# Cross-attention of a two-layer block: value products in groups of four slots, queries made and sent earlier, cell weights loaded one sequence later

### Which function is being tuned?

```python
def xattn(x1, x2, wq, wk, wv, wo, bo):       # x1: 32 x 100 x 128, x2: 32 x 1444 x 128, 16 heads of 8
    q = (x1 @ wq.T).reshape(b, n, HEADS, HEAD_DIM).transpose(0, 2, 1, 3)
    k = (x2 @ wk.T).reshape(b, m, HEADS, HEAD_DIM).transpose(0, 2, 1, 3)
    v = (x2 @ wv.T).reshape(b, m, HEADS, HEAD_DIM).transpose(0, 2, 1, 3)
    dots = jnp.einsum('bhnd,bhmd->bhnm', q, k) * SCALE
    attn = jax.nn.softmax(dots, axis=-1)
    out = jnp.einsum('bhnm,bhmd->bhnd', attn, v)
    return out.transpose(0, 2, 1, 3).reshape(b, n, DIM) @ wo.T + bo

x = x + tanh(g_xattn[0]) * xattn(layernorm(x), ctx_1024, ...)
x = x + tanh(g_ffn[0])   * cell_ffn(layernorm(x), ...)
x = x + tanh(g_xattn[1]) * masked_xattn(layernorm(x), ctx_1024, mask, ...)
x = x + tanh(g_ffn[1])   * moe_ffn(layernorm(x), ...)
```

### What was edited?

Four things. The value products are made after each fourth slot instead of each second, eight tiles in one go, and the buffers of probabilities go from four to eight. The steps of a query (statistics, normalized tokens, transpose, product, split) are at slots 5 to 20 instead of 24 to 37 (in the half turn ahead of layer 1 at slots 29 to 44), the list `order` and GpSimd's order follow. The DMA queue writes and reads the queries ahead of the keys; in the first turn it writes queries and keys, then reads queries and keys. The weights of the following block are loaded one turn later.

```diff
--- before.py
+++ after.py
@@ -438,7 +438,7 @@
         max_parts = sb("max_parts", [S, XH, len(COLS)])
         top, rest = sb("top", [S, XH]), sb("rest", [S, 2, XH])
         parts = sb("parts", [S, PAIRS, 3, 2], BF16)
-        probs = [sb(f"probs{r}", [P, 4 * S]) for r in range(4)]
+        probs = [sb(f"probs{r}", [P, 4 * S]) for r in range(8)]
         oT = sb("oT", [P, 4 * S])
         rden, o_n, o_nT = sb("rden", [S, XH]), sb("o_n", [S, D]), sb("o_nT", [D, S])
         bo = None if masked else sb("bo", [S, D])
@@ -470,7 +470,7 @@
             prep_copy = {s + 1: m for m, s in enumerate(SPACED)}
             high = {SPACED[3 + j] + 2: j for j in range(3)}
             middle = {SPACED[3 + j] + 3: j for j in range(3)}
-            norm, normalized, xn, xn_copy, q, split = (HALF + k for k in (0, 3, 6, 7, 10, 11))
+            norm, normalized, xn, xn_copy, q, split = 5, 8, 15, 16, 17, 18
 
 
 
@@ -480,8 +480,8 @@
         order = [] if masked else [("xn", lo), ("q", lo)]
         order += [("xn", lo + 1), ("q", lo + 1), ("place", lo, 0)]
         for b in range(lo, hi):
-            order += [(w, b - 1) for w in ("turned", "back", "product") if b > lo] + [("place", b, 1)]
-            order += [(w, b + 2) for w in ("xn", "q") if b + 2 < hi]
+            order += [(w, b - 1) for w in ("turned", "back", "product") if b > lo]
+            order += [(w, b + 2) for w in ("xn", "q") if b + 2 < hi] + [("place", b, 1)]
             order += [("place", b + 1, 0)] if b + 1 < hi else []
         order += [] if masked else [("mask", hi)]
         order += [(w, hi - 1) for w in ("turned", "back", "product")]
@@ -504,15 +504,16 @@
         def runs(b):
             return b >= lo
 
-        TWO_SLOTS = SLOTS // 2
+        GROUP = 4
+        VALUES = SLOTS // GROUP
 
         def values_at(b, s):
 
-            if s % 2 == 0:
+            if s % GROUP != 1:
                 return []
             if s == 1:
-                return [(b - 1, TWO_SLOTS - 1)] if b > lo else []
-            return [(b, (s - 3) // 2)]
+                return [(b - 1, VALUES - 1)] if b > lo else []
+            return [(b, (s - GROUP - 1) // GROUP)]
 
         SUMS = 1
 
@@ -543,6 +544,10 @@
 
             return b + 2 < hi and (b >= lo or layer == 1)
 
+        def ask_slot(b, s):
+
+            return s if b >= lo else s - HALF
+
         def stacks(b):
 
             return b + 2 < PREPARED and (b >= lo or layer == 0)
@@ -558,8 +563,9 @@
                 if not masked:
                     sp.dma_start(bo[:, :], A["L0_xattn_bo"].partition_broadcast(S)).then_inc(first_in, 16)
 
-                def stack_k(n):
-                    xs.write_k(sp, n, k_parts)
+                def stack_k(n, written):
+                    if not written:
+                        xs.write_k(sp, n, k_parts)
                     sp.wait_ge(xs.k_written[n % 3], (n // 3 + 1) * WRITES)
                     xs.read_k(sp, n, slice(0, PAIRS), xs.k_in[n % 3])
 
@@ -567,10 +573,15 @@
                     if b + 3 < PREPARED and stacks(b):
                         sp.wait_ge(xs.prep_out, (b + 2) * PREP + 3)
                         xs.load_ctx(sp, A, b + 3)
+                    first = b == -1
+                    if first:
+                        xs.write_q(sp, 1)
+                        xs.write_k(sp, 1, k_parts)
+                        xs.read_q(sp, 1)
+                    elif b + 2 < hi:
+                        xs.stack_q(sp, b + 2)
                     if stacks(b):
-                        stack_k(b + 2)
-                    if b + 2 < hi:
-                        xs.stack_q(sp, b + 2)
+                        stack_k(b + 2, written=first)
 
                 def stack_first_k():
 
@@ -591,7 +602,7 @@
                     xs.load_ctx(sp, A, lo + 2)
                 for b in range(lo - 1, hi):
                     turn(b)
-                    if b == lo:
+                    if b == lo + 1:
                         following.load(sp, A)
 
             @block.gpsimd
@@ -614,10 +625,10 @@
                     low(0)
                     low(1)
                 for b in range(lo - 1, hi):
+                    if asks(b):
+                        root(b + 2)
                     if prepares(b):
                         low(b + 2)
-                    if asks(b):
-                        root(b + 2)
                 if layer == 0:
                     following.first_root(nc, pool)
                 else:
@@ -713,16 +724,17 @@
 
                 def values(n, w):
 
-                    f, ch, pair0 = of_slot(2 * w)
-                    pe.wait_ge(xs.exp_out, n * SLOTS + 2 * w + 2)
+                    pe.wait_ge(xs.exp_out, n * SLOTS + GROUP * (w + 1))
                     if w == 0:
                         after(pe, xs.o_out, n)
-                    for tile in range(4):
-                        pair, t = pair0 + tile, tile % 2
-                        mm = nc.tensor.matmul(o_ps[32 * tile:32 * tile + 2 * (XD + 1), f * 2 * S:(f + 1) * 2 * S],
-                                              v[n % 3][:, ch, 2 * pair:2 * pair + 2, :].rearrange("k h d -> k (h d)"),
-                                              probs[(2 * w + tile // 2) % 4][:, t * 2 * S:(t + 1) * 2 * S],
-                                              start=(ch == 0 and f == 0), stop=(ch == CH - 1), skip_group_check=True)
+                    for i in range(GROUP * w, GROUP * (w + 1), 2):
+                        f, ch, pair0 = of_slot(i)
+                        for tile in range(4):
+                            pair, t = pair0 + tile, tile % 2
+                            mm = nc.tensor.matmul(o_ps[32 * tile:32 * tile + 2 * (XD + 1), f * 2 * S:(f + 1) * 2 * S],
+                                                  v[n % 3][:, ch, 2 * pair:2 * pair + 2, :].rearrange("k h d -> k (h d)"),
+                                                  probs[(i + tile // 2) % (2 * GROUP)][:, t * 2 * S:(t + 1) * 2 * S],
+                                                  start=(ch == 0 and f == 0), stop=(ch == CH - 1), skip_group_check=True)
                     mm.then_inc(xs.pv_mm, 1)
 
                 def out_transpose(n):
@@ -758,9 +770,9 @@
                         if prepares(b) and s in Slots.prep:
                             prep(b + 2, Slots.prep[s])
                         if asks(b):
-                            if s == Slots.xn:
+                            if ask_slot(b, s) == Slots.xn:
                                 xn_transpose(b + 2)
-                            if s == Slots.q:
+                            if ask_slot(b, s) == Slots.q:
                                 q_product(b + 2)
                         if placed_at(b, s):
                             turn_parts(*placed_at(b, s))
@@ -787,7 +799,7 @@
                     pe.wait_ge(xs.ones_in, 48)
                 for b in range(lo - 1, hi):
                     turn(b)
-                values(hi - 1, TWO_SLOTS - 1)
+                values(hi - 1, VALUES - 1)
                 out_transpose(hi - 1)
                 out_back(hi - 1)
                 out_product(hi - 1)
@@ -807,7 +819,7 @@
                         ins = nc.scalar.copy(k_parts[:, 0, c0:c0 + w], bank[:, 0:w])
                     else:
                         if m == 6 and n > 2:
-                            act.wait_ge(xs.pv_mm, (n - 2) * TWO_SLOTS)
+                            act.wait_ge(xs.pv_mm, (n - 2) * VALUES)
                         chunks = 4 if j < 2 else 3
                         ins = nc.scalar.copy(v[n % 3][:, 4 * j:4 * j + chunks, :, 0:XD].rearrange("k c h d -> k (c h) d"),
                                              bank[:, 0:chunks * P].rearrange("k (c d) -> k c d", d=XD))
@@ -832,13 +844,13 @@
 
                 def exponentials(n, i):
                     k = chunk_keys(of_slot(i)[1])
-                    after(act, xs.pv_mm, (n * SLOTS + i) // 2 - 1)
+                    after(act, xs.pv_mm, (n * SLOTS + i) // GROUP - 1)
                     act.wait_ge(xs.exp_mm, n * SLOTS + i + 1)
-                    nc.scalar.activation(probs[i % 4][0:k, :], exp_ps[i % 2][0:k, 0:4 * S], ACT.Exp, scale=SCALE
+                    nc.scalar.activation(probs[i % (2 * GROUP)][0:k, :], exp_ps[i % 2][0:k, 0:4 * S], ACT.Exp, scale=SCALE
                                          ).then_inc(xs.exp_out, 1)
 
                 def out_sums(n):
-                    act.wait_ge(xs.pv_mm, (n + 1) * TWO_SLOTS)
+                    act.wait_ge(xs.pv_mm, (n + 1) * VALUES)
                     nc.scalar.copy(oT[:, :], o_ps[:, 0:4 * S]).then_inc(xs.o_out, 1)
 
                 def turn(b):
@@ -976,17 +988,17 @@
                         if prepares(b) and s in Slots.high:
                             k_less_high(b + 2, Slots.high[s])
                         if asks(b):
-                            if s == Slots.norm:
+                            if ask_slot(b, s) == Slots.norm:
                                 xs.norm_begin(nc, chains["norm"], b + 2)
-                            if s == Slots.normalized:
```

(9 more changed lines are left out.)

### Where does the old version spend its time?

How to read it: one execution, slowest core, us unless ns; L and a number is a source line. 1 busy time by engine, 2 the same in 40 slices (tenths; PEclk the granted TensorE clock), 3 DMA queues, 4 the chain that set the end, 5 groups by cost and what they waited for, 6 DMA issues and landing times. The chain is left out here.

```text
span 751.1 us, 14427 instructions; the slowest of 8 cores (736.5 to 751.1 us)
## 1 busy us (share of the span) xinstructions
PE 647.7 (86%) x5125; PEld 379.0 (50%) x5125; DVE 465.7 (62%) x1366; ACT 395.2 (53%) x1003; POOL 139.5 (19%) x197
## 2 busy tenths in 40 slices
PE   3659799996999789999983899999999985996996
PEld 2333354443454366666651255555554443663776
DVE  1558568885576267776676967777877717354222
ACT  2323456765567546666660056666666642582431
POOL 1220110201001056666661001011000005200000
PEclk9955889999799989999995589999999995595999
DMA  4396628658370710000002112823700007000000
GB/s 101 105 157 149 123 67 122 152 150 124 94 122 12 142 28 1 2 2 2 1 1 57 28 47 57 127 49 87 118 1 1 3 5 219 1 2 1 1 1 11
DMA packets 32166, 46.36 MB, mean 62 GB/s; under 512 B 11726, under 2 KB 19030, under 8 KB 32096
## 3 DMA queue, kind: packets, MB, share of 16 engines
q1 hardware_dynamic: 31808, 45.45, 29.7%
q10 hardware_dynamic: 288, 0.00, 0.0%
HBM read 34.74 MB, written 10.31 MB: 60 GB/s over the span
## 5 line engine op out<-in xcount | busy, mean ns | idle before, releaser
L837 ACT ACTIVATE x_probs<-x_exp_ps 128x400 f32<-128x400 f32 (+1 forms) x384 | 185.2, 503 | 114.8 <-PE x_exp_ps L709 109.7
L683 PE MATMUL x_max_ps<-x_k_st,x_q_st 96*100 96x512 bf16 (+1 forms) x384 | 163.4, 437 | 31.6 <-issue 15.6
L891 DVE TENSOR_REDUCE x_max_parts<-x_max_ps 100x1 f32<-100x512 f32 (+1 forms) x192 | 116.5, 651 | 52.1 <-PE x_max_ps L683 49.9
L888 DVE CUSTOM_DVE_ANT_0 x_piece_masked<-x_max_ps,x_mask_q 100x512 bf16<-100x512 f32 (+1 forms) x192 | 119.4, 656 | 39.2 <-PE x_max_ps L683 36.0
L709 PE MATMUL x_exp_ps<-x_q_st,x_k_st 102*128 102x200 bf16 (+1 forms) x768 | 132.1, 255 | 1.7 <-ACT x_probs L837 1.2
L683 PEld LDWEIGHTS x_max_ps<-x_k_st,x_q_st 96*100 96x100 bf16 x384 | 50.0, 131 | 113.6 <-issue 41.3
L709 PEld LDWEIGHTS x_exp_ps<-x_q_st,x_k_st 102*128 102x128 bf16 (+1 forms) x768 | 75.2, 103 | 61.6 <-issue 13.4
L722 PE MATMUL x_o_ps<-x_probs,x_v 128*18 128x200 f32 x1536 | 105.1, 346 | 0.4 <-ACT x_probs L837 0.4
L602 POOL TENSOR_TENSOR x_k_parts<-x_k_rest,x_k_parts 128x512 bf16<-128x512 f32 (+1 forms) x24 | 26.8, 1125 | 281.6 <-ACT x_k_parts L822 281.6
L705 PE MATMUL x_exp_ps<-x_mask_k,ident_bf 128*128 128x400 bf16 x192 | 64.8, 338 | 0.5 <-ACT x_probs L837 0.5
L1379 ACT ACTIVATE cell_probs<-cell_s_ps,cell_neg_top 100x100 f32<-100x100 f32 x192 | 50.5, 353 | 0.2 <-DVE cell_neg_top L1430 0.2
(11 more groups left out here) (254 smaller groups left out, 965.7 us busy)
## 6 DMA issues: line engine op xcount, KB each, us to landing
x_k_dram<-x_k_parts SPq DMA_DIRECT2D x24, 361.0 KB
x_k_st<-x_k_dram SPq DMA_DIRECT2D x7, 1083.0 KB, 11.3
x_ctx_raw<-in_ctx SPq DMA_DIRECT2D x8, 704.0 KB
x_k_st<-x_k_dram SPq DMA_DIRECT2D x7, 722.0 KB, 15.4
x_k_st<-x_k_dram SPq DMA_DIRECT2D x9, 361.0 KB, 16.9
x_q_st<-x_q_dram SPq DMA_DIRECT2D x48, 50.0 KB, 2.6
moe_w<-in_L_ffn_w SPq DMA_DIRECT2D x1, 2048.0 KB, 11.0
x_q_dram<-x_q_par SPq DMA_DIRECT2D x8, 150.0 KB, 13.4
```

The costliest lines, as they stand in the source:

```text
L683: nc.tensor.matmul(max_ps[i % 3][0:S, 0:w], q_st[r][0:SPLIT, h // 2, (h % 2) * S:(h % 2) * S + S], k_st[r][0:SPLIT, h // 2, c0:c0 + w], st ...
L837: nc.scalar.activation(probs[i % 4][0:k, :], exp_ps[i % 2][0:k, 0:4 * S], ACT.Exp, scale=SCALE).then_inc(xs.exp_out, 1)
L888: nc.vector.tensor_tensor_reduce(piece_masked[:, i % 2, 0:w], piece, mask_q[:, c0:c0 + w], 1.0, LEAST, ALU.add, ALU.max, max_parts[:, h, j ...
L891: nc.vector.tensor_reduce(max_parts[:, h, j:j + 1], piece, AX_X, ALU.max).then_inc(xs.max_out, 1)
```

### How long did it take before?

| | us |
|---|---|
| time, median of 3 runs (lowest to highest) | 753.33 (753.06 to 754.94) |
| the profiled execution's own time | 752.64 |
| its span on the slowest core (core 4) | 751.1 |
| spans of the eight cores | 736.5 to 751.1 |
| busy on core 4: PE, DVE, ACT, POOL | 647.7, 465.7, 395.2, 139.5 |
| granted TensorE clock, mean, core 4 | 0.891 |
| first layer, waits of PE at L683: in the stretch 75 to 94 us; at 188 us | 4.9; 6.35 |
| second layer, PE busy in the 38 us from 488 us on | 38.00 |
| issues by SPq: first key reads of sequence 1; its query write; its query read | 65.40; 66.78; 84.85 |
| issue of a key read to its landing, lowest, median, highest | 7.2, 14.7, 18.1 |
| duration of one product at L722 (median) | 0.345 |

### What happened to the run time?

The edit saved 3.4% of the run time.

| | before | changed |
|---|---|---|
| time, us: median (lowest to highest) of four runs | 754.03 (753.06 to 754.94) | 727.98 (727.11 to 729.9) |
| ratio, 95% interval | | 0.9658, 0.9633 to 0.9683 |
| spans of the eight cores, us | 736.5 to 751.1 | 723.3 to 725.6 |
| median of the eight spans, us | 742.2 | 724.55 |

The account below looks back on a forecast made before the run. The prediction took TensorE to bound both cross-attention loops where transfers keep up. It summed 16 us (stops and clock) + 11 us (joined value products) - 2 us (given back) = 25 us, so 728 us, range 717 to 741.

Parts of the forecast that it names:

- Stops and clock: First cross-attention loop: two TensorE stops, 4.9 and 6.35 us, and 4 us of slow clock behind each go; 16 us together.
- The worry that the late keys would leave part of the first stop: First cross-attention loop: sequence 1's key reads land about when TensorE wants them, so part of the 4.9 us stop may stay.
- Joined value products: Both cross-attention loops: joining two value groups saves 0.15 us a join in the second (7 us), half in the first (4 us).
- the forecast's upper bound: Value products in both cross-attention loops: joining two groups saves at most 0.22 us, and 96 joins 21 us.
- busy 38 of 38 us: Second cross-attention loop: TensorE was busy 38.00 of 38 us, taken as a sign that it bounds the loop.
- What is given back: Cross-attention loops: VectorE's fuller first half and the longer last value group cost 2 us.
- 9 us net of joins and give-back: Cross-attention loops: 11 us saved by joining value groups, less 2 us for VectorE's fuller first half and the longer last group.

### Why was the prediction right in its time and wrong in two of its terms?

**The main cause.** Most of the gain is two stops of TensorE in the first cross-attention, in which it waited for stacked queries or keys to come back from DRAM, and the half clock behind each. In the changed kernel with the value products in groups of two again, which leaves the joins out, sequence 0 of that layer took 48.07 us instead of 53.05 and sequence 2 43.05 instead of 52.73 (medians of the eight cores). That is 14.7 us of the 17.65 us that the median core gained. The two stops have different causes. The second came from the cell weights in the queue ahead of a sequence's keys: with the weights alone moved, in the old kernel, sequence 2 took 43.05 us; with the weights alone moved back, in the changed kernel, 53.77 us where the changed kernel took 41.97. The first came from the query write behind the key reads: with that order alone put back sequence 0 took 51.97 us instead of the changed kernel's 47.36.

**Stops and clock, forecast 16 us: 14.7 us, the cause right and the clock's part too large.** The forecast took stops of 4.9 and 6.35 us from one core and 4 us of slow clock behind each. Over the eight cores the stops were 1.0 to 4.9 and 6.0 to 8.8 us. Sequence 2 lost 7.0 to 10.7 us by the old place of the weights; less each core's own stop, 1.0 to 3.5 us are left for the clock (on that one core, 3.4). Of the 14.7 us the stops' medians over the cores (3.0 and 6.9 us) make up 9.9, and 4.8 are left for the slow clock behind both. Behind the first stop the clock was at half too; core 4 of the kernel before, busy PE, PEld, DVE, ACT, POOL, then clock, DMA share and GB/s:

```profile
92.00:96.00 4.00, 4.00 (x22) 1.70 (x21) 2.31 (x6) 1.74 (x4) 0.00 (x0) 0.50 0.00 0
```

The worry that the late keys would leave part of the first stop held too: 0.2 to 1.7 us are left on four cores, ended by the keys' transfer. The Trainium skill, DMA: Bandwidth & Descriptors, section "Queues, rings and completion order", says that each DMA engine takes a ring's descriptors in ring order. By that rule a small write behind large reads waits for them. The traces agree: on the slowest core of the kernel before, the five query writes of 150 KB behind key reads took 13.1 to 18.1 us from issue to landing, the other three 2.1 to 4.7 us. In the changed kernel one of the eight, right behind a context load, took 16.7 us, the others 1.9 to 4.9.

**Joined value products, forecast 11 us: wrong.** The forecast took 0.15 us a join in the second layer and half in the first. With groups of two put back (734.69 us for the whole kernel, against 727.98), the seven sequences that can be compared (all but the first of the first layer, which varies by core) showed 3.55 us for 84 joins, 0.04 us each. The median core's whole span differed by 4.85 us. The last sequence of each layer was even slower with joined groups (by 0.69 and 1.79 us). What failed is the step from a saving on TensorE to a saving in time. The saving on TensorE is there: two groups took 1.10 us and a joined one 0.90. But a joined group keeps TensorE from making scores for 0.9 us, ScalarE runs out of scores, and as there are only two score banks TensorE cannot run ahead to make up for it; it then waits for ScalarE. In the last sequence the weight load ahead of the scores waited 4.0 us for ScalarE with groups of two; with joined groups it waited 6.5 us, and the product behind it another 2.8. With a third score bank in the last two sequences the waits for ScalarE in the first of them (3.3 us, 16 of them) vanished and the join was worth 0.23 us there, the full 0.22 us of the forecast's upper bound, and 0.08 in the second, where two banks had made it a loss; the bank took 1.58 and 3.12 us off these sequences with groups of four, and 0.00 and 0.42 us with groups of two. The bank was tried in these two sequences alone; for the others the two banks are the likely cause, not a shown one. The forecast had read "busy 38 of 38 us" as "TensorE is the limit, so most of what it saves is saved". The changed kernel's row of the same 38 us, in which it is somewhat further in its work, reads 37.43:

```profile
488.00:526.00 38.00, 37.43 (x354) 21.18 (x347) 28.86 (x100) 23.48 (x50) 1.71 (x5) 1.00 0.61 109
```

A part of the work got shorter, and a wait took its place. The Trainium skill, TensorEngine Tiling (Array Packing), section "Key Properties", says that a change of tiling mode drains TensorE. A value group is four products in column tiles between two whole-array ones, and the trace agrees as far as it goes: where two of the four changes of two groups are gone, TensorE needs 0.20 us less. That the draining is what costs it was not isolated.

**What is given back, forecast 2 us: too small.** The queries in slots 5 to 20 cost 2.33 us in the first and 0.93 us in the second sequence of the second layer, seen with groups of two, against the kernel before. That is 3.3 us. The losses of the joined groups in the last sequences (2.5 us) are counted above, within the 3.55. In the first layer the new slots cost nothing that can be seen, and they gain nothing either: sequence 2 takes 43.05 us with old and new slots. The forecast had put this term down to VectorE's fuller first half. On core 3, in the second sequence of the second layer, the maxima's weight load waited 4.3 us for VectorE where it had waited 3.1 in the kernel before, which fits, but no run isolates the engine.

**Why the sum came out all the same: in part by luck.** In the profiled executions the median core gained 17.65 us, not 25. In the sequences these are 14.7 us of stops and clock and 3.55 of joins (with 0.7 more in the first sequence), less 3.3 given back; the last 2 us or so lie outside the cross-attentions and were not traced to a cause. The rest of the forecast's 25 us was made up by the slowest core. Before, core 4 was 8.9 us above the median of the cores: 2.4 us in the first sequence, whose stop was longest there, and 6.4 us in the experts' stretch (138.20 us against a median of 131.78). There its clock rose later than that of its neighbour core 3; both of before, the same stretch:

```profile
640.00:660.00 20.00, 20.00 (x115) 12.66 (x114) 6.83 (x25) 11.56 (x41) 3.52 (x8) 0.61 0.00 1
```

```profile
640.00:660.00 20.00, 19.50 (x171) 13.12 (x170) 11.03 (x38) 16.49 (x58) 4.75 (x10) 1.00 0.01 2
```

115 products in 20 us against 171. In the changed kernel's profiled run no core had this, and the slowest was 1.05 us above the median. So 7.85 us of the 25.5 come from the spread of the cores, which the forecast did not reason about, and its 9 us net of joins and give-back shrank to about 1. It was not one odd run: in the sixteen runs of the kernel before that the experiments' ratios rest on, the slowest core was 3.8 to 11.6 us above the median (6.9 in the middle), in the four of the changed kernel 1.1 to 3.1 (1.8). By these runs some 5 us come from the spread and 19 from the median core. Part of it belongs to the change, as the stops differed by core. The late clock also came on two cores of the old kernel with the weights alone moved (138.8 and 138.9 us), and on one of the changed kernel with the third score bank and groups of two (138.3 us). Whether the change makes it rarer, and what decides which core gets it, stays open.

### What carries over to other kernels?

In one queue of transfers, look at each wait ahead of the late one: a load needed 100 us later can sit in front of a read needed in 20, and moving it is worth the stop and the slow clock behind it. A row that says an engine is busy all the time doesn't say that a saving on it is a saving in time; ask how far its consumers can run while it is away, and count the buffers between them, as bunching work may need one more. Read a change in sequences or stages and over all cores: of the slowest core's gain here 8 us were spread between cores, and stops of one core were up to 4 us off those of another.

### What was not expected of the hardware?

The time of an undisturbed sequence repeats to some hundredths of a microsecond over all eight cores and over kernels (43.94 to 43.95 us for sequence 1 in the medians of the four kernels with groups of four), so a difference of 0.44 us in twelve joins could be read from a profile where the timing of whole kernels has an interval of some 4 us.

The expert stage came in separate levels and not in a spread: 130 to 132.3 us on sixty cores, and 138.2 to 138.9 us on the four that had the late clock, of the 64 cores of the eight profiled executions.
